# Moving the context ahead of a later tile's scores, and the norms into the output projection's bank

### What is the reference?

```python
def layer(x, wqkv, qs, ksc, wo, lg, lb, w1, b1, w2, b2):
    q, k, v = split(shift_token(x) @ wqkv, 3)           # 8 heads of 64
    q, k = rotary_xpos(l2norm(q) * qs, l2norm(k) * ksc)
    o = local_attention(q, k, v)                        # windows of 64, own and previous window
    x = x + o @ wo
    h = shift_token(x)
    h = (h - mean(h)) / sqrt(var(h) + 1e-5) * lg + lb
    a, g = split(h @ w1 + b1, 2)                        # 341 hidden features each
    return x + (a * gelu(g)) @ w2 + b2

def ffn(x):
    for l in range(2):
        x = layer(x, ...)
    return x

x = x + 0.5 * ffn(layernorm(x))
x = x + mixer(layernorm(x))
x = x + 0.5 * ffn(layernorm(x))
```

### Which lines change?

The context of tile k-4 runs in step k, behind the values and ahead of the scores; before, the context of tile k-3 ran at the end of step k. Its copy on ScalarE moves with it, between the two squares. The norms leave bank 6 (`OB`) for bank 7 (`OT`), which the output projection uses, and the centering matmul runs behind the values. The three up projection blocks run in the order 0, 1, 2 instead of 0, 2, 1, except in the last two chunks. The value buffers become four.

```diff
-HB_ORDER = (0, 2, 1)
+HB_ORDER = (0, 1, 2)
+LAST_ORDER = (0, 2, 1)
...
-        v, vmix = ([vk[:, at + INNER * i:at + INNER * (i + 1)].rearrange("p (h d) -> p h d", h=H) for i in range(3)]
+        vmix, v = ([vk[:, at + INNER * i:at + INNER * (i + 1)].rearrange("p (h d) -> p h d", h=H) for i in range(3)]
...
+        v.append(take(H, DH))
...
+        def block_order(cg):
+
+            return HB_ORDER if cg % LCHUNKS < LCHUNKS - 2 else LAST_ORDER
...
# scores
-                    pe.wait_ge(s_hid, FB * (c0 + c) + 2)
+                    pe.wait_ge(s_hid, FB * (c0 + c) + FB)
...
# context
-                if norm_at(m, k) is not None:
-                    pe.wait_ge(s_vare, norm_at(m, k)[0] + 1)
-                if norm_at(m, k - 1) is not None:
-                    pe.wait_ge(s_yn, norm_at(m, k - 1)[0] + 1)
+                if downs_at(k - 1) is not None:
+                    pe.wait_ge(s_fin, c0 + downs_at(k - 1) + 1)
                 if downs_at(k) is not None:
-                    pe.wait_ge(s_fin, c0 + downs_at(k) + 1)
+                    pe.wait_ge(s_hid, FB * (c0 + downs_at(k)) + 2)
...
-                        for w, vv in ((0, vmix[t % 3]), (1, v[t % 3])):
+                        for w, vv in ((0, vmix[t % 3]), (1, v[t % 4])):
...
# out_project
+                if norm_at(m, k) is not None:
+                    pe.wait_ge(s_vare, norm_at(m, k)[0] + 1)
+                if norm_at(m, k - 1) is not None:
+                    pe.wait_ge(s_yn, norm_at(m, k - 1)[0] + 1)
...
# center_chunk
-                if done(k - 4):
-                    pe.wait_ge(s_eo, t0 + done(k - 4))
+                if done(k - 5):
+                    pe.wait_ge(s_res, t0 + done(k - 5))
+                if m == 0 and k == 4:
+                    pe.wait_ge(s_bc, 1)
...
-                if c:
-                    pe.wait_ge(s_fin, c0 + c)
...
-                    norm_center(pe, n, OB, hsh)
+                    norm_center(pe, n, OT, hsh)
...
# ups
                     elif f == 1:
                         pe.wait_ge(s_res, t0 + done(k - 4))
-                        pe.wait_ge(s_eo, t0 + done(k - 3))
+                        pe.wait_ge(s_eo, t0 + done(k - 4))
...
# downs
+                pe.wait_ge(s_eo, t0 + done(4 * c + 6))
...
# the steps of macaron_pe
-                if norm_at(m, k) is not None:
-                    center_chunk(k)
                 if norm_at(m, k - 1) is not None:
                     spread_chunk(k - 1)
                 if live(k - 1):
                     values(k - 1)
+                if norm_at(m, k) is not None:
+                    center_chunk(k)
+                if live(k - 4):
+                    context(k - 4, k)
                 if live(k - 2):
                     scores(k - 2, k)
...
-                    norm_var(pe, norm_at(m, k)[0], OB)
+                    norm_var(pe, norm_at(m, k)[0], OT)
...
                 if live(k - 4):
                     out_project(k - 4, k)
-                if live(k - 3):
+                if k == STEPS - 1:
                     context(k - 3, k)
...
# value_copy (macaron_act)
+                if t > 3:
+                    act.wait_ge(s_pv, t - 3)
                 if t > 2:
-                    act.wait_ge(s_pv, t - 2)
-                if t > 1:
-                    act.wait_ge(s_vm[(t - 2) % 3], 32 * ((t - 2) // 3 + 1))
+                    act.wait_ge(s_vm[(t - 3) % 3], 32 * ((t - 3) // 3 + 1))
...
# the steps of macaron_act
+                if live(k - 1):
+                    value_copy(k - 1)
                 if norm_at(m, k) is not None:
                     n, outer, c = norm_at(m, k)
-                    norm_square(act, n, OB, norm_dst(outer))
-                if live(k - 1):
-                    value_copy(k - 1)
+                    norm_square(act, n, OT, norm_dst(outer))
                 if live(k):
                     square(k, QB, 0, s_rq, s_sqq)
+                if live(k - 4):
+                    context_copy(k - 4)
+                if live(k):
                     square(k, KB, INNER, s_rk, s_sqk)
...
-                if live(k - 3):
+                if k == STEPS - 1:
                     context_copy(k - 3)
...
# the steps of macaron_dve
-                    norm_vare(dve, norm_at(m, k)[0], OB)
+                    norm_vare(dve, norm_at(m, k)[0], OT)
```

More of the change, by code:

```diff
@@ L41 @@
 NPAR = 10
-INITS = 11
+INITS = 12
 DIN, NS = 2 * D, 16
@@ L421, in down_blocks @@
         def down_blocks(pe, l):
-            for u, f in enumerate(HB_ORDER):
+            for u, f in enumerate(LAST_ORDER):
                 w = HB[f][1]
@@ L425, in down_blocks @@
             last.then_inc(s_down, 1)
+        def block_order(cg):
+            return HB_ORDER if cg % LCHUNKS < LCHUNKS - 2 else LAST_ORDER
         def gelu_block(act, cg, u):
-            l, f = cg % LCHUNKS // CHUNKS, HB_ORDER[u]
+            l, f = cg % LCHUNKS // CHUNKS, block_order(cg)[u]
             w = HB[f][1]
@@ L597, in center_chunk @@
                 n, outer, c = norm_at(m, k)
-                if done(k - 4):
-                    pe.wait_ge(s_eo, t0 + done(k - 4))
+                if done(k - 5):
+                    pe.wait_ge(s_res, t0 + done(k - 5))
+                if m == 0 and k == 4:
+                    pe.wait_ge(s_bc, 1)
                 if n:
                     pe.wait_ge(s_yn, n)
-                if c:
-                    pe.wait_ge(s_fin, c0 + c)
                 if outer is not None:
                     ready(outer)
-                    norm_center(pe, n, OB, main(outer))
+                    norm_center(pe, n, OT, main(outer))
                 else:
                     pe.wait_ge(s_hsh, 32 * (c0 + c + 1))
-                    norm_center(pe, n, OB, hsh)
+                    norm_center(pe, n, OT, hsh)
             def spread_chunk(k):
                 n = norm_at(m, k)[0]
-                if done(k - 3):
-                    pe.wait_ge(s_eo, t0 + done(k - 3))
+                if done(k - 4):
+                    pe.wait_ge(s_res, t0 + done(k - 4))
                 pe.wait_ge(s_vare, n + 1)
-                norm_spread(pe, n, OB)
+                norm_spread(pe, n, OT)
             def ups(c, k):
@@ L641, in bias_up @@
                 pe.wait_ge(s_w1, 16 * (DEPTH + 1))
+                pe.wait_ge(s_yn, norm_at(0, 2)[0] + 1)
                 for l in range(DEPTH):
@@ L698, in macaron_pe @@
             last_l, i, cg, n = DEPTH - 1, RUN - 1, c0 + LCHUNKS - 2, inner_norm(m, LCHUNKS - 1)
-            first, second, third = HB_ORDER
+            first, second, third = LAST_ORDER
             pe.wait_ge(s_yn, n)
@@ L776, in value_copy @@
                 act.wait_ge(s_v, t + 1)
+                if t > 3:
+                    act.wait_ge(s_pv, t - 3)
                 if t > 2:
-                    act.wait_ge(s_pv, t - 2)
-                if t > 1:
-                    act.wait_ge(s_vm[(t - 2) % 3], 32 * ((t - 2) // 3 + 1))
-                act.activation(v[t % 3][:, :, :], TQ[:, :].rearrange("p (h c) -> p h c", h=H),
+                    act.wait_ge(s_vm[(t - 3) % 3], 32 * ((t - 3) // 3 + 1))
+                act.activation(v[t % 4][:, :, :], TQ[:, :].rearrange("p (h c) -> p h c", h=H),
                                ACT.Copy).then_inc(s_ev, 1)
@@ L956, in macaron_dve @@
                     n, outer, c = norm_at(m, k - 1)
-                    norm_scale(dve, n, OB, norm_dst(outer))
+                    norm_scale(dve, n, OT, norm_dst(outer))
                 if live(k - 2):
@@ L1094, in mix_values @@
                     sp.wait_ge(s_pv, t - 2)
-                sp.dma_start(vmix[t % 3][0:64, :, :], v[t % 3][0:64, :, :]).then_inc(s_vm[t % 3], 16)
-                sp.dma_start(vmix[t % 3][64:128, :, :], v[(t + 2) % 3][64:128, :, :]).then_inc(s_vm[t % 3], 16)
+                sp.dma_start(vmix[t % 3][0:64, :, :], v[t % 4][0:64, :, :]).then_inc(s_vm[t % 3], 16)
+                sp.dma_start(vmix[t % 3][64:128, :, :], v[(t + 3) % 4][64:128, :, :]).then_inc(s_vm[t % 3], 16)
             sp.wait_ge(s_yn, n0 + 1)
@@ L1732, in _ @@
             pool.memset(kT[:, :, :, :], 0.0).then_inc(s_init, 1)
-            for i in range(3):
+            for i in range(4):
                 pool.memset(v[i][:, :, :], 0.0).then_inc(s_init, 1)
```

### Where does the old version spend its time?

How to read it: one execution, slowest core, us unless ns; L and a number is a source line. 1 busy time by engine, 2 the same in 40 slices (tenths; PEclk the granted TensorE clock), 3 DMA queues, 4 the chain that set the end, 5 groups by cost and what they waited for, 6 DMA issues and landing times. The chain is left out here.

```text
span 898.6 us, 22946 instructions
## 1 busy us (share of the span) xinstructions
PE 817.5 (91%) x8866; PEld 542.1 (60%) x8866; DVE 624.9 (70%) x1230; ACT 586.5 (65%) x1749; POOL 507.9 (57%) x239
## 2 busy tenths in 40 slices
PE   4789999999999998988989958999999999999986
PEld 2366656666666666744568625766666666666652
DVE  3799878879998988627153347786776768687532
ACT  1477888787878786614531228877778777878750
POOL 4878848585867676101000058885868676676600
PEclk9999999999999999999989989999999999999998
DMA  6233311111121111046475411121211212121110
GB/s 211 54 81 95 131 36 38 37 36 43 31 48 25 37 25 39 10 113 163 123 219 157 165 36 43 42 47 27 49 33 41 48 25 49 25 49 25 37 37 23
DMA packets 55841, 57.31 MB, mean 64 GB/s; under 512 B 5387, under 2 KB 40629, under 8 KB 55349
## 3 DMA queue, kind: packets, MB, share of 16 engines
q1 hardware_dynamic: 55732, 55.84, 23.7%
HBM read 27.25 MB, written 3.41 MB: 34 GB/s over the span
## 5 line engine op out<-in xcount | busy, mean ns | idle before, releaser
L1036 POOL TENSOR_TENSOR arena<-arena 128x1024 f32<-128x1024 f32 x64 | 151.0, 2360 | 141.8 <-DVE arena L881 140.9
L1043 POOL TENSOR_TENSOR rn<-smax,exp_half 128x16 f32<-128x16 f32 x64 | 187.5, 2930 | 20.3 <-DVE smax L920 18.0
L800 ACT ACTIVATE arena<-bank,mx 128x128 f32<-128x128 f32 x512 | 180.2, 397 | 1.5 <-DVE mx L890 1.5
L374 POOL TENSOR_TENSOR rstd<-vare,exp_half 128x4 f32<-128x4 f32 x28 | 29.4, 1053 | 204.7 <-DVE vare L368 204.7
L1051 POOL TENSOR_TENSOR arena<-arena,rn 128x1024 f32<-128x1024 f32 x64 | 128.9, 2014 | 5.0
L800 ACT ACTIVATION_READ_ACCUMULATOR arena<-bank,mx 128x1 f32 x512 | 122.3, 239 | 0.0
L890 DVE TENSOR_REDUCE mx<-bank 128x4 f32<-128x512 f32 x128 | 82.1, 683 | 25.4 <-PE bank L531 23.6
L879 DVE TENSOR_TENSOR arena<-bank,arena 128x512 f32<-128x512 f32 x128 | 87.4, 683 | 14.4 <-PE bank L475 13.5
L902 DVE TENSOR_TENSOR arena<-arena,rsum 128x512 f32<-128x512 f32 x128 | 94.2, 777 | 2.2
L418 PE MATMUL bank<-arena,w 128*128 128x512 f32 (+1 forms) x192 | 91.6, 624 | 2.5 <-DVE xa L385 0.9
L575 PE MATMUL bank<-arena,vk 128*64 128x64 f32 x2048 | 76.5, 227 | 14.0 <-ACT arena L772 8.2
(11 more groups left out here) (171 smaller groups left out, 1495.0 us busy)
## 6 DMA issues: line engine op xcount, KB each, us to landing
vk<-vk SPq DMA_DIRECT2D x128, 128.0 KB, 2.3
arena<-kpad SPq DMA_DIRECT2D x32, 512.0 KB, 7.0
arena<-xa SPq DMA_DIRECT2D x32, 128.0 KB, 2.3
arena<-xb SPq DMA_DIRECT2D x32, 128.0 KB, 2.3
arena<-in_wqkv SPq DMA_DIRECT2D x4, 768.0 KB, 5.0
rotd<-arena SPq DMA_DIRECT2D x1, 2048.0 KB, 7.8
arena<-rotd SPq DMA_DIRECT2D x2, 1024.0 KB, 8.2
x_main<-in_x SPq DMA_DIRECT2D x4, 256.0 KB, 4.1
```

The costliest lines, as they stand in the source:

```text
L800: last = act.activation(prob[:, r, j, :], SC[r][:, j * P:(j + 1) * P], ACT.Exp, bias=mx[:, 4 * r + j:4 * r + j + 1], accum_out=esum[:, t % ...
L1036: pool.tensor_tensor(t1[t % 2], t1[t % 2], t2[t % 2], ALU.add).then_inc(s_add, 1)
L1043: pool.tensor_tensor(rn[:, :], smax[:, t % 2, :], exp_half[:, :], ALU.pow).then_inc(s_rn, 1)
```

### How fast was the old version?

| | |
|---|---|
| median of 3 runs | 900.51 us (898.62 to 901.74) |
| profiled execution, its own time | 900.52 us |
| span of the profile | 898.6 us |
| mean granted TensorE clock | 0.979 of full speed |
| TensorE matmuls (PE) busy | 817.5 us, 91% of the span |
| VectorE (DVE) busy | 624.9 us, 70% |
| ScalarE (ACT) busy | 586.5 us, 65% |
| GpSimd (POOL) busy | 507.9 us, 57% |

### What did the forecast say?

TensorE was taken to bound the second pass, while it waits in the first. The new projection waits, 17.6 us, less 11 us of waits won, gave +6.6 us: 900.5 + 6.6 = 907 us, between 895 and 917.

### What happened to the run time?

Run time went up by 3.0%.

The changed kernel takes 926.5 us (median of 4 runs, 924.5 to 929.2) against 899.6 us before: a ratio of 1.030, 95% interval 1.026 to 1.034. The prediction was 907 us, slower, with a range up to 917. In the profiled executions the span grows from 898.6 to 922.6 us, 24.0 us.

A forecast was written before the change was run, and what follows sets the result against it.

The forecast's parts named there:

- The idle time of the wait: Output projection in 16 norm steps: waits about 1.1 us each for VectorE's variance read, uncovered, 17.6 us in all.
- What follows the wait: Second pass of attention and feed-forward layers: no matmul added or dropped, so only new waits can move it.
- The credit of 11 us: Context's wait for probability copies and centering's for shifted rows: about 11 of 15.7 us counted as won.
- The first pass as a place with slack: First pass: the new wait falls into slack TensorE loses anyway, so only the second pass pays, 8.8 us.
- The strongest way to the other side: Only the second pass pays, 8.8 us, and all 15.7 us are won: about 893.5 us; faster had chance 0.25.
- the 15.7 us: Whole run: context's 8.2 us wait for probability copies plus centering's 7.5 us for shifted rows; most should go.
- The up projections' order: Up projections: the new order changes nothing, since the residual their second block now needs ends in good time.

### Why was the prediction right in direction and wrong in size?

**The main cause.** The norms share a PSUM bank with the output projection, which therefore waits for VectorE's read of the variances, and TensorE, which bounds the second pass, waits with it; behind these waits its clock falls. With only the four columns of variances written to another bank, and all else of the change kept, the kernel took 893.8 us instead of 926.5: 32.7 us, more than the whole loss. With the bank move alone on the kernel before, it took 930.3 us against 899.3.

**The idle time of the wait: right.** It was forecast as 1.1 us in each of 16 norm steps, 17.6 us, read from the kernel before as the difference of two chains that start at the scores' end (2.77 us to the end of the variance read, 1.67 us to the projection). The trace after shows 16 waits of 16.5 us in all, 13 of them of 1.10 or 1.11 us. The Trainium skill, "PSUM — Partial Sum Buffer", in "PSUM bank collisions raise a hardware error", says why the four columns cannot just be kept apart inside the bank: accesses of two engines have to be ordered by bank and 32-partition quadrant, not by address. No run here let two engines collide.

**What follows the wait: the step that failed most.** The sum priced the shared bank as idle time alone, 17.6 us, and left the speed of the matmuls as it was; the forecast said that with no matmul added or dropped only new waits could move the second pass. The bank cost 32.7 us, 15.1 us more. Six of the waits of 1.10 or 1.11 us are followed by a fall of TensorE's granted clock to its lower level (0.81 and 0.76 in two 4 us windows, from 1.00), each worth about 1.7 us; without these waits no norm step between 56 and 460 us or between 536 and 836 us shows such a fall. Of the 29.5 us between the profiled spans of the changed kernel and of the one with the variances in another bank, 16.5 us are the wait, 3.6 us other waits and gaps, and 9.4 us longer busy time of the same 8866 matmuls (821.5 against 812.1 us).

Only part of the 9.4 us is the clock in these two executions. Their mean granted clocks, 0.972 over 922.6 us and 0.977 over 893.1 us, are 25.8 and 20.5 us of full speed lost, 5.3 us more in the changed kernel: the other one has falls of its own elsewhere. About 2 us belong to the waits themselves: a norm step lost 1.24 us, of which the row of waits counts 1.10, as the projection otherwise starts 0.14 us before the end of the matmuls ahead of it. Some 2 us stay unexplained. This execution of the changed kernel had the highest clock of its four. From the medians of all runs (0.965 against 0.979) the clock is worth, by an estimate, about 13 us; with the 16.5 us and the 2 us of the waits that makes about 32 of the 32.7 us.

**The credit of 11 us: the second step that failed.** It took waits that the rows of before show (8.2 us of the context for the probability copies, 7.5 us of the centering for shifted rows) as mostly won once these matmuls moved. The rows did go: the first to nothing, the second to 1.0 us. But the probability copies still end late, and the next matmuls in TensorE's order, the transposes, write into the banks that these copies empty: they now wait 6.4 us for the same copies. And the values wait 13.6 us for the query copy instead of 2.2 us. The centering, which stood in front of them and covered this, is the likely reason: with it left there and only the bank moved, the values wait 2.3 us, and with the context put back behind the scores they still wait 12.7 us. With the shared bank out of the way, all the rest of the change is worth 5.5 us (899.3 to 893.8), half of the credit, and not by the forecast's mechanism: TensorE's idle time is 81.1 us before and 81.0 us in that run, and what shrinks is its busy time (817.5 to 812.1 us). Why it shrinks is open; the granted clock, 0.979 and 0.977, is not the reason.

**The sum put right.** In spans: -5.5 for the rest of the change, +16.5 for the wait, +9.4 for the longer busy time, +3.6 for other waits and gaps, +24.0 us. The forecast had +17.6 - 11 = +6.6.

**The first pass as a place with slack: wrong.** The strongest way to the other side, 893.5 us, let the first pass absorb the wait, so that only the second pays, 8.8 us. By the time of the query projection of the last tile of the first pass the changed kernel is 13.3 us behind (357.43 against 344.16 us), and the second pass adds 8.8 us up to the same place (from 14.9 to 23.7): the first pass paid more, not less. That the second pass added just 8.8 us is luck, as this figure holds the wait, the clock and the gain of the rest. The forecast also put only 1.5 of the 15.7 us in the second pass. That is the wait between 600 and 840 us; from 540 us to the end the same two waits make 6.4 us (4.5 of the centering, 1.9 of the context).

**The up projections' order: right to leave out.** Their wait for the residual is 0.8 us in two pieces in either kernel. That TensorE bounds the second pass was right too, as the wait is there in full at the end of a period of four steps. From one query projection to the one four steps on, it took 42.8 us (693.82 to 736.62), against 41.6 (668.70 to 710.27) with the variances in another bank and 42.0 before (675.51 to 717.49).

**A late rival refuted.** Was it the scores, 1.2 us later in every step because of the context ahead of them? In the run with the variances in another bank they are as late, and the kernel takes 0.5% less than before. A third run, with the context behind the scores in the changed kernel, took 948.5 us; there the projection waits 19.8 us for the copy of the context and 24.7 us for the variances, and VectorE's scaling of the probabilities collides with GpSimd, so it settles nothing about the scores. What the place of the context is worth by itself stays open.

### What carries over to other kernels?

Before moving a small result into a bank, list who writes that bank next and how long the reader of the small result is behind: the difference of the two chains was paid in full here, where the writer's engine bounds the stage, and the lower clock behind the waits came on top. Put such a result where the next writer is a step away; here four columns in another bank were worth 32.7 us. When a wait disappears from the rows, look at what the next instruction on that engine needs: if it is the same late result, nothing is won.

### What did the runs show of the hardware?

- In the two passes of the changed kernel a wait of TensorE of 1.10 or 1.11 us was followed by the lower clock in 6 of 13 cases and not in the others; with the bank move alone on the kernel before it was 7 of 13. The mean granted clock varied from 0.961 to 0.972 between the four runs of the changed kernel, and from 0.975 to 0.982 between the ten of the kernel with the variances in another bank.
- VectorE's multiplication of 128x512 fp32 values, both operands in SBUF, took 2.39 us instead of 0.69 where it began behind a GpSimd operation of 2.02 us on SBUF; with the context behind the scores in the changed kernel the mean over the whole execution rose from 801 ns to 1075 ns. The Trainium skill, "SBUF — State Buffer", in "SBUF: two separate sides", describes this: an operation of VectorE with two inputs in SBUF and one of GpSimd that reads SBUF lock the shared ports against each other, and the loser stands still for the whole instruction. The trace agrees: VectorE's operation began 0.17 us after GpSimd's (712.35 against 712.18) and ended 0.54 us after it (714.74 against 714.20).
